# Two mixture-of-experts routers: left-over features as row tiles, 64 moving columns in the second, slot counts summed ahead of the rank products, one-hot rows laid out by expert

**Profiler page.** One profiled execution on the slowest core, in us unless ns is written; L12 is line 12 of the kernel. 1 busy time (PEld: TensorE's weight loads), 2 busy tenths in 40 slices (PEclk: granted clock), 3 DMA queues, 4 the chain that ended last, 5 costly groups with the idle time before them and its releaser, 6 DMA issues.

```text
span 587.8 us, 12505 instructions
## 1 busy us (share of the span) xinstructions
PE 488.1 (83%) x4418; PEld 452.3 (77%) x4419; DVE 314.5 (54%) x1026; ACT 207.4 (35%) x437; POOL 154.6 (26%) x148
## 2 busy tenths in 40 slices
PE   3999999986523596899999679778999999999960
PEld 3999997466522385799998667668999999999950
DVE  1668999678999897222221648693222222222207
ACT  3630014967993166233334241351111121211110
POOL 1492000000001000565533100006444444443120
PEclk9999999999557786999999789669999999999985
DMA  8984300000007322687772695024675556656018
GB/s 309 409 335 110 103 1 1 1 4 0 0 2 264 87 109 107 172 214 181 178 179 35 188 289 211 0 109 123 184 216 179 167 167 191 195 172 207 27 53 296
DMA packets 41259, 84.86 MB, mean 144 GB/s; under 512 B 7872, under 2 KB 23786, under 8 KB 40186
## 3 DMA queue, kind: packets, MB, share of 16 engines
q1 hardware_dynamic: 33818, 72.81, 38.5%
q0 software_dynamic: 7392, 11.41, 8.6%
HBM read 70.33 MB, written 13.86 MB: 143 GB/s over the span
## 4 chain that ended last, share of the span: by engine, by line
PE 71%; DVE 16%; ACT 5%; DMA 4%; issue 2%; POOL 0%; SPq 0%; ACTq 0%; DVEq 0%; POOLq 0%
PE ps L1184 19%; PE ps L897 14%; PE ps L1160 13%; PE ps L1168 7%; DVE h L1973 2%; PE ps L1046 2%; PE ps L878 1%; PE ps L1151 1%; PE ps L877 1%; DVE xT L1820 1%; PE ps L978 1%; DVE arena L1674 1%; DMA h<-made 1%; DMA xT<-rows,from_i 1%; DMA made<-xT,to_i 1%
## 5 line engine op out<-in xcount | busy, mean ns | idle before, releaser
L1184 PE MATMUL ps<-arena,xn 128*128 x696 | 123.1, 327 | 2.1 <-ACT xn L787 2.1
L1184 PEld LDWEIGHTS ps<-arena,xn 128*128 128x128 f32 x696 | 111.8, 190 | 4.2 <-issue 3.9
L520 POOL DMA_INDIRECT xT<-rows,from_i x58 | 56.3, 971 | 163.9 <-DVE from_i L1834 120.8
L535 POOL DMA_INDIRECT made<-xT,to_i x58 | 67.9, 1170 | 99.2 <-DVE xT L1872 65.7
L897 PE MATMUL ps<-arena 128*128 128x192 f32 (+1 forms) x588 | 85.6, 335 | 8.9 <-ACT arena L561 8.9
L897 PEld LDWEIGHTS ps<-arena 128*128 128x128 f32 (+1 forms) x588 | 83.8, 196 | 9.4 <-ACT arena L561 8.6
L1160 PE MATMUL ps<-xn,arena 128*128 128x128 f32 x696 | 86.7, 275 | 0.0
L1160 PEld LDWEIGHTS ps<-xn,arena 128*128 128x128 f32 x696 | 84.8, 192 | 0.0
L790 ACT ACTIVATE xn<-ps 128x384 f32<-128x384 f32 x78 | 32.6, 493 | 141.3 <-PE ps L1170 114.3
L1860 DVE COPY xn<-ps 128x128 f32<-128x128 f32 x58 | 16.9, 292 | 115.2 <-PE ps L1152 115.2
L787 ACT ACTIVATE xn<-ps,b_all 128x128 f32<-128x128 f32 x114 | 30.8, 388 | 60.6 <-PE ps L1170 49.0
(11 more groups left out here) (384 smaller groups left out, 763.5 us busy)
## 6 DMA issues: line engine op xcount, KB each, us to landing
arena<-ffn_a SPq DMA_DIRECT2D x58, 384.0 KB, 3.9
arena<-ffn_b SPq DMA_DIRECT2D x116, 96.0 KB, 4.3
arena<-x_blocks SPq DMA_DIRECT2D x16, 384.0 KB, 7.0
arena<-x_strips SPq DMA_DIRECT2D x3, 1536.0 KB, 11.9
arena<-ffn SPq DMA_DIRECT2D x4, 1152.0 KB, 15.8
rows<-xn SPq DMA_DIRECT2D x8, 384.0 KB, 2.3
arena<-made SPq DMA_DIRECT2D x8, 384.0 KB, 6.3
arena<-tok_w SPq DMA_DIRECT2D x8, 288.0 KB, 7.4
```

Of the source, the lines that this page charges most:

```text
L520: pool.indirect_dma_start(sx[:, k % 6], None, F["src"], bass.IndirectOffsetOnAxis(from_i[:, k:k + 1], 0)).then_inc(sem(f"sx_in{k % 6}"), 16)
L535: pool.indirect_dma_start(F["made"], bass.IndirectOffsetOnAxis(to_i[:, k:k + 1], 0), yo[:, k % 3], None, compute_op=(ALU.add, ALU.bypass)[ ...
L1184: mm = pe.matmul(ps[:, result_bank(k, N), 0:DIM], hT[:, u % 2, 128 * c:128 * c + 128], F["w2"][:, bass.ds(e2 + DIM * c, DIM)], start=(c == ...
```

**Old kernel.**

| what | value |
| --- | --- |
| median of 3 runs | 589.58 us (586.23 to 591.54) |
| the profiled execution, its own time | 589.57 us |
| its span in the profile | 587.8 us |
| mean granted TensorE clock over the span | 0.909 |
| PE busy | 488.1 us (83%) |
| VectorE (DVE) busy | 314.5 us (54%) |
| ScalarE (ACT) busy | 207.4 us (35%) |
| chain that ended last | PE 71%, DVE 16%, ACT 5%, DMA 4% |
| its largest lines | PE L1184 19%, L897 14%, L1160 13%, L1168 7%; L878 1%, L877 1%; L1170 is not among them |
| L1160, passes and busy time | 696 passes, 86.7 us |
| L1168, passes and busy time | 348 passes, 44.1 us |
| 208.0 to 220.0 us: PE busy, granted clock | 11.62 us, 0.87 |
| 220.0 to 224.3 us: PE busy, granted clock | 2.36 us, 1.00 |
| 364.0 to 377.0 us: PE busy, granted clock | 11.56 us, 0.79 |

**Reference program.**

```python
def _L0_ffn_ref(x, gate_w, gate_b, gate_center, w1, b1, w2, b2):
    scores = jnp.einsum('bnc,ce->bne', x, gate_w) + gate_b          # E = 4
    p_experts = jax.nn.softmax(scores - gate_center, axis=-1)
    expert = jnp.argmax(p_experts, axis=-1).reshape(-1)
    ...
def _L1_ffn_ref(x, w_fc, w_proj, w_gate):
    router_logits = jnp.einsum('btc,ce->bte', x, w_gate)            # NE = 8, K = 2
    router_probs = jax.nn.softmax(router_logits, axis=-1)
    top_p, top_i = jax.lax.top_k(router_probs, K)
    top_p = top_p / jnp.sum(top_p, axis=-1, keepdims=True)
    ...
h = _L0_tok_ref(x, ...)
h = h + _L0_attn_ref(_layernorm(h), ...)
h = h + _L0_ffn_ref(_layernorm(h), ...)
h = h + _L1_attn_ref(_layernorm(h), ...)
h = h + _L1_ffn_ref(_layernorm(h), ...)
```

**Change tried.**

- The blocks 2 and 3 of `xT1` go to partitions 64 to 127. The left-over products become `left_over_logits`: they contract over 64 partitions, tile t from the lower half and tile t + 8 from the upper half of the array, side by side in two PSUM banks. The lower rows of the gate's weights are copied to the upper ones (by ScalarE) instead of zeroed (by GpSimd).
- The second router's gate columns are repeated to 64 moving columns, so its logits take two PSUM banks.
- VectorE scans the one-hot rows along the slots (`so_far`) before the rank products. Counts and ranks then come from the products: ones times the last column of each expert, and a triangle minus one (`above_bf`) times the one-hot rows plus ones times the scan. The scan of sums behind the products, a subtraction and an addition go.
- The one-hot rows are stored by expert, tile and choice, as the later steps read them.

```diff
@@ -246,9 +246,10 @@
             cols = 16 * F["E"] * F["sel"]
             return rt[:, 512:512 + cols // 2].bitcast(BF16)
 
-        def by_expert(F):
-
-            return one_hot(F).rearrange("p (s t e) -> p e t s", e=F["E"], s=F["sel"])
+        def so_far(F):
+
+            cols = 16 * F["E"] * F["sel"]
+            return rt[:, 640:640 + cols // 2].bitcast(BF16)
 
         def at_least(eng, s, value):
 
...
@@ -317,7 +318,7 @@
 
         def xT1_half(stage, i):
 
-            r = 64 * (i % 2) if stage == 2 else 0
+            r = 64 * (i % 2 if stage == 2 else i // 2)
             return xT1[r:r + K1, 512 * i:512 * i + 512]
 
         def lin_ps(t):
...
@@ -336,7 +337,7 @@
 
         def logit_ps(n):
 
-            banks = (ps[:, 4:8, :].rearrange("p a b -> p (a b)"), ps[:, 1, :])[n]
+            banks = (ps[:, 4:8, :].rearrange("p a b -> p (a b)"), ps[:, 1:3, :].rearrange("p a b -> p (a b)"))[n]
             return banks.rearrange("p (t r e) -> p t r e", t=NTOK, e=(E0, E1)[n])
 
         def repeated(ap, width):
...
@@ -487,10 +488,8 @@
             pool.memset(xT1[K1:128, :], 1.0).then_inc(sem("pool_set"), 1)
             pool.wait_ge(sem("pool_set"), 1)
             link(pool.memset(wnat[96:128, 5:7, :], 0.0))
-            for w in gate_w1:
-                pool.memset(w[K1:128], 0.0).then_inc(sem("pool_set"), 1)
             pool.memset(wnat[64:128, 4, :], 0.0).then_inc(sem("pool_set"), 1)
-            pool.wait_ge(sem("pool_set"), 4)
+            pool.wait_ge(sem("pool_set"), 2)
             pool.wait_ge(sem("w_row"), 1)
             for n, (P, b) in enumerate(TRIPLES + [(None, 0), (None, 1)]):
                 half = slice(3 * (n % 2), 3 * (n % 2) + 3)
@@ -801,6 +800,9 @@
                 if N % 3:
                     tile(N - 1, (N - 1) % 6)
 
+            act.wait_ge(sem("gate_out"), 1)
+            for w in gate_w1:
+                act.activation(w[K1:128], w[0:K1], ACT.Copy)
             transposed(1)
             all_norms(0)
             hot_rows(F0)
@@ -867,17 +869,24 @@
             def logits(F, i):
 
                 n = F["n"]
-                if i == 0:
-                    pe.wait_ge(sem("pool_set"), 3)
                 pe.wait_ge(sem("xT0_ready"), 4 * (1 + 2 * n) + i + 1)
-                pe.wait_ge(sem("xT1_ready"), 4 * (1 + 2 * n) + i + 1)
-                lg, width = logit_ps(n), (128, 32)[n]
+                lg, width = logit_ps(n), (128, 64)[n]
                 for t in range(4 * i, 4 * i + 4):
-                    cols = slice(128 * t, 128 * t + 128)
-                    pe.matmul(lg[:, t, :], xT0[:, cols], repeated(gate_w0[n][:], width), start=True, stop=False, skip_group_check=True)
-                    mm = pe.matmul(lg[:, t, :], xT1[:, cols], repeated(gate_w1[n][:], width), start=False, stop=True, skip_group_check=True)
-                if i == 3:
-                    mm.then_inc(sem("lg_ps"), 1)
+                    pe.matmul(lg[:, t, :], xT0[:, 128 * t:128 * t + 128], repeated(gate_w0[n][:], width),
+                              start=(t % (512 // width) == 0), stop=False, skip_group_check=True)
+
+            def left_over_logits(F, i):
+
+                n = F["n"]
+                pe.wait_ge(sem("xT1_ready"), 4 * (1 + 2 * n) + i + 3)
+                lg, width = logit_ps(n), (128, 64)[n]
+                for t in range(4 * i, 4 * i + 4):
+                    for half in range(2):
+                        rows, tok = slice(64 * half, 64 * half + 64), t + 8 * half
+                        mm = pe.matmul(lg[:, tok, :], xT1[rows, 128 * tok:128 * tok + 128], repeated(gate_w1[n][rows], width),
+                                       start=False, stop=True, skip_group_check=True)
+                        if t == 7:
+                            mm.then_inc(sem("lg_ps"), 1)
 
             def spread(n, bank, turn_bank):
 
@@ -1122,14 +1131,14 @@
             def router(F):
 
                 n, E = F["n"], F["E"]
-                pe.wait_ge(sem("chosen"), n + 1)
+                pe.wait_ge(sem("chosen"), 2 * n + 1)
                 cols = E * 16 * F["sel"]
 
-                def of_slots(bank):
-                    return ps[:, bank, 0:cols].rearrange("p (e t s) -> p e t s", e=E, s=F["sel"])
-
-                pe.matmul(of_slots(6), ones_bf[:], by_expert(F), start=True, stop=True)
-                pe.matmul(of_slots(5), below_bf[:], by_expert(F), start=True, stop=True).then_inc(sem("rank_ps"), 1)
+                per = 16 * F["sel"]
+                pe.matmul(ps[:, 5, 0:cols], above_bf[:], one_hot(F), start=True, stop=False)
+                pe.wait_ge(sem("chosen"), 2 * n + 2)
+                pe.matmul(ps[:, 6, 0:E], ones_bf[:], so_far(F)[:, per - 1:cols:per], start=True, stop=True).then_inc(sem("rank_ps"), 1)
+                pe.matmul(ps[:, 5, 0:cols], ones_bf[:], so_far(F), start=False, stop=True).then_inc(sem("rank_ps"), 1)
 
                 keep_clock((14, 28)[n], 3)
                 pe.wait_ge(sem("hot"), n + 1)
...
@@ -1302,7 +1313,9 @@
             turn_rows(3, 3, 10)
             logits(F1, 1)
             logits(F1, 2)
+            left_over_logits(F1, 0)
             logits(F1, 3)
+            left_over_logits(F1, 1)
             router(F1)
             experts(F1)
 
@@ -1766,11 +1779,11 @@
                 ge = rt[:, 256:256 + 16 * E].rearrange("p (t e) -> p t e", e=E)
                 a16, b16, c16, d16 = (rt[:, 384 + 16 * x:400 + 16 * x] for x in range(4))
                 chosen = one_hot(F)
-                oh = chosen.rearrange("p (s t e) -> p s t e", e=E, s=sel)
+                oh = chosen.rearrange("p (e t s) -> p s t e", e=E, s=sel)
                 own = rt[0:1, 1560:1560 + N]
                 dve.memset(rt[:, 488:488 + E], -ROUND - 1)
                 link(dve.scalar_tensor_tensor(own, cst[0:1, C_TILE:C_TILE + N], float(E), cst[0:1, C_TILE:C_TILE + N], ALU.is_lt, ALU.mult))
-                dve.wait_ge(sem("lg_ps"), n + 1)
+                dve.wait_ge(sem("lg_ps"), 2 * n + 2)
                 if n == 0:
 
                     link(dve.tensor_tensor(lg, lg_of(n, E), stat[:, 464:480].unsqueeze(2).to_broadcast([128, NTOK, E]), ALU.mult))
@@ -1781,31 +1794,29 @@
                     link(dve.scalar_tensor_tensor(lg, oh[:, 0], -1e30, lg_of(n, E), ALU.mult, ALU.add))
                     ins = choose(oh[:, 1], lg, c16, ge, b16, E)
                 ins.then_inc(sem("chosen"), 1)
+                dve.wait_ge(sem("chosen"), 2 * n + 1)
+                dve.tensor_tensor_scan(so_far(F), cst[:, F["seg"]:F["seg"] + cols], chosen, 0.0, ALU.mult, ALU.add).then_inc(sem("chosen"), 1)
                 if n:
                     link(dve.tensor_tensor(d16, c16, a16, ALU.subtract))
                     dve.tensor_tensor(d16, d16, stat[:, 464:480], ALU.mult).then_inc(sem("exp_in"), 1)
-                dve.wait_ge(sem("rank_ps"), n + 1)
-                tot, sums = rt[:, 768:768 + cols], ps[:, 6, 0:cols]
-                inc = rt[:, 1024:1024 + cols]
-                link(dve.tensor_tensor_scan(inc, cst[:, F["seg"]:F["seg"] + cols], sums, 0.0, ALU.mult, ALU.add))
+                dve.wait_ge(sem("rank_ps"), 2 * n + 1)
+                tot, inc = rt[:, 768:768 + cols], rt[:, 1024:1024 + cols]
 
                 back = rt[:, 488:488 + E]
                 nt, nti, first, ahead = (rt[:, 448 + 8 * x:448 + 8 * x + E] for x in range(4))
-                link(dve.tensor_scalar(nt, inc[:, per - 1:cols:per], 1.0, 1 / 128, ALU.max, ALU.mult))
+                link(dve.tensor_scalar(nt, ps[:, 6, 0:E], 1.0, 1 / 128, ALU.max, ALU.mult))
                 link(dve.tensor_scalar(nt, nt, 127 / 128 - 0.49609375, ROUND, ALU.add, ALU.add))
                 link(dve.tensor_tensor_scan(nti, back, nt, 0.0, ALU.add, ALU.add))
                 link(dve.scalar_tensor_tensor(first, nti, ROUND + E, nt, ALU.add, ALU.subtract))
-                dve.tensor_tensor(ahead, first, cst[:, C_IOTA:C_IOTA + E], ALU.subtract)
-
-                link(dve.tensor_tensor(inc, inc, sums, ALU.subtract))
-                link(dve.tensor_tensor(inc, ps[:, 5, 0:cols], inc, ALU.add))
-                r3 = inc.rearrange("p (e s) -> p e s", e=E)
+                link(dve.tensor_tensor(ahead, first, cst[:, C_IOTA:C_IOTA + E], ALU.subtract))
+
+                dve.wait_ge(sem("rank_ps"), 2 * n + 2)
+                ranks, r3 = (x.rearrange("p (e s) -> p e s", e=E) for x in (ps[:, 5, 0:cols], inc))
                 low3 = tot.rearrange("p (e s) -> p e s", e=E)
-                dve.scalar_tensor_tensor(low3, r3, 128.0, ahead.unsqueeze(2).to_broadcast([128, E, per]), ALU.is_lt, ALU.mult)
-                link(dve.scalar_tensor_tensor(r3, first.unsqueeze(2).to_broadcast([128, E, per]), 128.0, r3, ALU.mult, ALU.add))
+                dve.scalar_tensor_tensor(low3, ranks, 128.0, ahead.unsqueeze(2).to_broadcast([128, E, per]), ALU.is_lt, ALU.mult)
+                link(dve.scalar_tensor_tensor(r3, first.unsqueeze(2).to_broadcast([128, E, per]), 128.0, ranks, ALU.mult, ALU.add))
```

(13 more changed lines are left out.)

**Outcome.** The kernel needs nearly the same time, 0.48% less.

The kernel after the change takes 586.24 us (median of 20 runs, 583.37 to 588.03) against 588.89 us for the kernel before (20 runs, 585.79 to 593.06). The ratio is 0.9952 with a 95% interval of 0.9931 to 0.9974: faster by 0.3 to 0.7%, some 2.7 us. The profiled execution took 588.03 us, its span is 586.2 us and its mean granted clock 0.914; it is the slowest of the 20 runs. The kernel before was run again beside the experiments, where its median was 586.95 us (25 runs) and 587.48 us (19 runs). Its runs come in two groups, one of 585 to 590 us and one over 590 us, and the median moves with the share of the second: 9 of 20, 6 of 25, 5 of 19. The ratios and their intervals come from all runs of both kernels and are not the quotient of the two medians.

The account below looks back on a forecast made before the run. The prediction took each router as one serial chain from row transposes to the gather; 1.4 + 0.4 us in the first and 2.1 + 1.4 us in the second sum to 5.3 us, so 589.6 becomes 584.3 us, range 580.5 to 588.3.

Parts of the forecast that it names:

- The first router's wait for the logits gives 1.4 us.: First router: VectorE, idle 1.57 us for the logits, should hardly wait once left-over products become half-height pairs; 1.4 us gained.
- 24 units replace 32.: First router's logits on TensorE: a half-height pair costs about one full pass (0.118 against 0.110 us), so fewer units run.
- The second router's wait gives 2.1 us.: Second router, wait of 3.24 us: fewer, wider products end 2.7 us earlier if the clock holds, 1.3 if it falls.
- Behind the choice 0.4 us and 1.4 us come out.: After the choice: subtract/add steps go; 0.4 us in the first router, 1.5 less 0.1 us given back in the second.
- that choosing the experts would cost the same: Both routers: the sum over slots moves ahead of the product at equal cost; no loss entered for writing one-hot rows.
- Time taken out of that chain comes out of the end.: Each router is one serial chain up to the gather feeding the experts, so all 5.3 us should leave the total.
- The way to end slower: the lower clock level at the experts' start.: Thinner router products drop the clock as experts start: some 120 passes cost 11 us, net 595 us; slower by over 1%: 0.06.

**Why the prediction was right in direction and range, and twice too large in size.**

The prediction was 584.3 us, 5.3 us less than the 589.6 us of the profile then known, in a range of 580.5 to 588.3 us. Measured were 586.24 us against 588.89 us, 2.65 us less. **The main cause of the gain is the new way to the logits.** With that part of the change alone (left-over products as pairs of half height, 64 moving columns in the second router) the kernel had a ratio of 0.9963 [0.9936, 0.9990] to the kernel before, against 0.9952 [0.9931, 0.9974] for the whole change; the rest of the change alone had 1.0035 [1.0003, 1.0066].

In the runs the gain has this shape: the kernel before has a group of runs over 590 us, 9 of 20, and the kernel after has none of 20. Without that group the medians are 586.71 and 586.24 us, only 0.47 us apart. The group goes with the pairs: over all kernels that were run ten times or more, it has 1 of 52 runs where the left-over products are pairs (with 32 or 64 columns, with either form of the ranks) and 27 of 84 where they are not (64 columns alone still 3 of 10). That the gain comes through the shorter wait alone is therefore argued, not shown: 64 columns alone took 1.78 us off the second router's way in the trace, and the ratio was 1.0013 [0.9976, 1.0050]. How the pairs remove the group is open.

In the points below, a router's way runs from the last row of `h` (the rows of all tokens) that it needs, over VectorE's first read of the logits and the choice of experts (up to the last write of one-hot rows), to `from_i`, the list of rows that the gather fetches. Point by point:

- *The first router's wait for the logits gives 1.4 us.* It gave 1.09 us in the profiled execution (idle time 1.57 to 0.47 us). That execution had a lower clock when the router began (granted clock 0.69 from 213 to 217 us); in three others with this code (0.92 to 1.00 there) VectorE read the logits 7.49 us after the last row of `h`, against 9.02 us before, 1.53 us less. The step was right.
- *24 units replace 32.* A unit is a full-height product or a pair of half-height ones side by side. The count was right, its price a little low. On the chain of waits of the kernel after (start, us, what, passes) the products alternate between full (L875) and half height (L886):

```profile
219.07 1.79 PE ps L875 x16
220.85 1.09 PE ps L886 x16
221.94 1.09 PE ps L875 x8
223.03 1.14 PE ps L886 x16
```

  Sixteen half-height passes, eight pairs, take 1.09 us where eight full passes at 0.11 us, the rate of the first row, would take 0.88 us. The eight full passes between them take 1.09 us as well: each change of height costs about 0.2 us, an estimate from these rows. The Trainium skill, "TensorEngine Tiling (Array Packing)", Key Properties, says that "Changing tiling mode (not just tile) drains the TensorE"; these rows agree with it.
- *The second router's wait gives 2.1 us.* 2.38 us were measured. The estimate was the mean of 2.7 us with a clock that holds and 1.3 us with one that falls. The clock held (1.00, against 0.77 in the kernel before): VectorE read the logits 6.13 us after `h` instead of 8.51 us. So the size for that case was 0.3 us too high, and the mean came closer by averaging it with the other. With 32 columns put back in the changed kernel the clock fell to 0.78 between the two events and the read came at 7.38 us, so in these executions 1.25 us of the 2.38 are the clock's and the rest that of fewer units. Counted the other way round it is 1.78 us and 0.60 us: with 64 columns alone in the kernel before the read came 6.73 us after `h`.
- *Behind the choice 0.4 us and 1.4 us come out.* 0.51 us and 1.96 us came out. In the second router the last multiplication fell from 0.64 to 0.42 us, which the sum didn't have, and what stands between the choice and the counts (the wait for the rank sums and the scan) gave 0.94 us, where the sum had some 0.6 us.
- *A step that failed: that choosing the experts would cost the same.* The prediction followed what the new layout of the one-hot rows does to the steps that read them and never looked at the one that writes them. That step went from 0.23 to 0.43 us in the first router and from 0.29 to 0.71 us, twice, in the second, and a read in between by 0.07 us: 1.11 us lost on the chain. Written along the tiles, to the same places, it took 0.22 and 0.30 us again.
- *Time taken out of that chain comes out of the end.* This is the larger miss in size. The sum over both routers, 1.09 + 2.38 + 0.51 + 1.96 - 1.11 = 4.83 us, came close to the predicted 5.3 us, in part by luck, as the loss in the writes stands against gains behind the choice that were larger than predicted; and the median moved by 2.65 us. Next to the routers nearly all of it stayed: VectorE was 2.36 us ahead of the kernel before at the second `from_i` and still 1.9 us ahead in its experts. The rest is a difference between the two executions elsewhere. The prediction took one execution of the kernel before as the kernel. In it the last row of `h` ahead of the first router came at 213.45 us; in the seven others profiled it came at 213.11 to 216.34 us, the latest in the kernel after the change. Of these 2.89 us, 1.35 us were there at VectorE's first instruction, which waits for ScalarE and that for the first weights from memory (before, then after the change):

```profile
11.66 1.53 DVE L1383 SCALAR_TENSOR_TENSOR arena<-arena 64x192 f32<-64x192 f32 x4 [11.66 <-ACT arena L561]
```

```profile
13.01 0.75 DVE L1396 SCALAR_TENSOR_TENSOR arena<-arena 64x192 f32<-64x192 f32 x2 [13.01 <-ACT arena L560]
```

  In the six others it started at 11.52 to 13.13 us, the latest in a kernel with the old logits, so this part is not the change's doing. Counted from that instruction, the last row of `h` came 201.6 to 202.2 us later in the four kernels without the new logits and 202.2 to 203.3 us later in the four with them; whether that is chance or a cost of the change is not shown. From the first router's `from_i` to the second's `h` it took 133.5 to 135.8 us. An example in the kernel after the change, products of the attention's projection that the change doesn't touch, some 4.4 us apart:

```profile
197.53 0.37 PE L1126 MATMUL ps<-wpT,arena 67*128 67x192 bf16 x1
...
201.91 0.25 PE L1126 MATMUL ps<-wpT,arena 67*128 67x192 bf16 x1
```

  They start 0.16 us apart at first and 0.09 us at the end. In the kernel before they take 0.25 us and start 0.09 us apart throughout, and VectorE, 1.84 us behind the kernel before at 193 us, is 2.90 us behind from 198.5 us on. The granted clock of a stretch differs from execution to execution of unchanged code, and a single trace of each kernel mixes that with the change.
- *The way to end slower: the lower clock level at the experts' start.* It was seen twice, at 1.6 us each and not at the 11 us feared: with the ranks and layout alone (first experts), and with 32 columns put back (second experts). In the profiled execution of the kernel after, which had both parts and 64 columns, it wasn't there.

What stays open is where the other 2 us of the 4.83 us are in the median. The second router's clock doesn't fall in all executions with its old logits: with only the layout changed, they came at 6.71 instead of 8.51 us after `h`, so 1.8 us of the gain may be had only in some; how often is not known. The rank part by itself shortened the chain behind the logits by 1.43 us and was 0.03 to 0.66% slower; a lower clock at the experts' start is seen in its trace, but that it is caused by this part is argued, not shown. And the runs over 590 us are not explained: 64 columns alone kept the clock up in the router, and 3 of 10 runs were still there. The pairs were not tried without the rest of the new logits (the changed filling of the gate's upper rows), so the group's going is tied to the two together.

**What to carry to other kernels.**

When a layout is changed for its readers, price the writer too, in the order in which it writes: the remedy here was to swap two loops of one instruction. Where a chain of small steps is cut by a few microseconds in a kernel of several hundred, read the gain from the chain's own events, but size the total by many runs, since stretches that nobody touched differ by some 1 to 3 us from one execution to the next. Where the runs of a kernel come in two groups, look at the groups and not only at the median: here most of the gain was that one of them went. Fewer products may still have to be wide enough to keep TensorE's clock: with pairs and 32 columns it fell in the one execution profiled, and with 64 in none of four.

**What the runs showed of the hardware that was not expected.**

- A write of 16-bit results whose innermost step is 32 or 64 bytes: 0.43 us for 64 elements and 0.71 us for 128 per partition, so 0.20 and 0.42 us more than in one piece, some 3.2 ns for each element, an estimate from these rows. With steps of 4 bytes 128 elements took 0.30 us. Reading with the long step is dear too, but less: 128 elements took 0.36 instead of 0.29 us.
- TensorE's lower level, 1.2 GHz, came in the second router's logits in three of four profiled executions with 32 moving columns (before, ranks and layout alone, 32 columns put back: granted clock 0.72 to 0.78 between `h` and the read) and in none of four with 64, at 2.4 GHz throughout (1.00). The same instructions as before, with only the layout of the one-hot rows changed, once kept the clock (1.00). The Trainium skill, "TensorE: Matmul & The Clock Gate", What's actually happening, says of the slow products at a kernel's start that their number is "run-variable". These executions show such a difference in the middle of a kernel.
- Executions of unchanged code differ before the clock does: VectorE's first instruction, behind the first loads, started at 11.52 to 13.13 us in four executions whose code is the same up to there (before, ranks and layout alone, the layout alone, 64 columns alone), at a granted clock of 1.00 in each.
